# Start of attention with half the input projected, and the second layer's gate carried with the routed rows

## The diff under test

Front: blocks 0 to 3 are projected and split as before. The input of blocks 4 to 7 is loaded at once into memory of its own. Their projections go through two other PSUM banks, blocks 4 and 5 ahead of the row maxima and 6 and 7 between the first ten of them; ScalarE takes q and k with their bias, GpSimd makes the first rest and the third part, VectorE only v. SyncE loads quad 0 once blocks 0 and 1 are stored, and the waits of TensorE, VectorE and ScalarE for all blocks are gone or moved behind the first maxima. The split q lies in `mixed` instead of `xa`.

End: a scattered row has one more word, the gate of its slot, copied in by GpSimd ahead of the scatter, which so waits for the whole routing. VectorE multiplies each of the 71 output tiles by the gates. At the end VectorE makes two plain sums of 128 x 512 for each block, and GpSimd none. ScalarE's loop over the expert tiles is unrolled by 8 instead of 2.

```diff
@@ -44,7 +44,7 @@
 FC = FF // P
 W1C = FF + FC
 SHARED = 2
-ROW = D + 1
+ROW = D + 2
 PAD_TILES = 24
 DUMP = 2 * TOKENS
 SLOTS = (1, 2)
...
@@ -263,6 +264,7 @@
         v_quad = [m.rearrange("p (k h c) -> p k h c", h=GROUP, c=VPAD) for m in v_mem]
         probs = xa[:, 0:TOKENS].rearrange("p (s u n) -> p s u n", u=2, n=BLOCK)
         half_max = [part(KT * GROUP * HALVES).rearrange("p (k h s) -> p k h s", k=KT, h=GROUP) for r in range(RING)]
+        x_late = [xa[:, n * BLOCK:(n + 1) * BLOCK] for n in range(BLOCKS - EARLY_BLOCKS)]
         row_max = [part(KT * GROUP).rearrange("p (k h) -> p k h", k=KT) for r in range(RING)]
         neg_max = [part(KT * GROUP).bitcast(BF16).rearrange("p (k s h) -> p k s h", k=KT, s=2) for r in range(RING)]
         max_store = [sb(f"max_store{r}", [P, BLOCK]) for r in range(RING)]
@@ -277,8 +279,8 @@
 
         SPLIT = 3 * BLOCK // 2
         split = [[m[:, p * SPLIT:(p + 1) * SPLIT].bitcast(BF16).rearrange("p (s n) -> p s n", s=3)
-                  for p in range(SPLITS)] for m in (xa, xb)]
-        one_rows = xa[0:MAX_ROWS, SPLITS * SPLIT:SPLITS * SPLIT + SEQ].bitcast(BF16)
+                  for p in range(SPLITS)] for m in (mixed, xb)]
+        one_rows = mixed[0:MAX_ROWS, SPLITS * SPLIT:SPLITS * SPLIT + SEQ].bitcast(BF16)
 
         taken[0] = 0
 
...
@@ -471,26 +478,31 @@
                 sp.wait_ge(v_made.sem, v_made.reuse(g))
                 sp.dma_start(blk_a[g % 2][:, :], xT[:, g * BLOCK:(g + 1) * BLOCK]).then_inc(x_in[g % 2].sem, 16)
 
-            X_AHEAD = 4
-            for g in range(X_AHEAD):
+            for g in range(2):
                 load_x(g)
-            for g in range(BLOCKS):
-                if g + X_AHEAD < BLOCKS:
-                    load_x(g + X_AHEAD)
+            sp.wait_ge(const_step, CONSTS)
+            for r in range(RING):
+                for at in (SPLIT_ROWS, TILE_ROWS + SPLIT_ROWS):
+                    sp.dma_start(k_rows[r][at:at + MAX_ROWS, :, :],
+                                 one_rows.rearrange("p (t n) -> p t n", t=2)).then_inc(ones_in, 16)
+            for n, memory in enumerate(x_late):
+                g = EARLY_BLOCKS + n
+                sp.dma_start(memory, xT[:, g * BLOCK:(g + 1) * BLOCK]).then_inc(x_late_in, 16)
+            for g in range(2, EARLY_BLOCKS):
+                load_x(g)
+            store_split(0)
+            store_split(1)
+            for p in range(2):
+                sp.wait_ge(split_out[p].sem, split_out[p].done(0))
+            load_quad(0, 0)
+            for g in range(2, 6):
                 store_split(g)
-                if g == BLOCKS - 3:
-                    sp.wait_ge(const_step, CONSTS)
-                    for r in range(RING):
-                        for at in (SPLIT_ROWS, TILE_ROWS + SPLIT_ROWS):
-                            sp.dma_start(k_rows[r][at:at + MAX_ROWS, :, :],
-                                         one_rows.rearrange("p (t n) -> p t n", t=2)).then_inc(ones_in, 16)
-                    for p in range(2):
-                        sp.wait_ge(split_out[p].sem, split_out[p].done(0))
-                    load_quad(0, 0)
             load_quad(1, 1)
+            for g in range(6, BLOCKS):
+                store_split(g)
+            load_max(0, 0, 0)
             for stored in split_out:
                 sp.wait_ge(stored.sem, stored.done(BLOCKS // SPLITS - 1))
-            load_max(0, 0, 0)
             attend(0, 0)
             with sp.Fori(0, 4) as j:
                 for first in (1, 2, 3):
...
@@ -613,14 +625,22 @@
             assert made[0] == CONSTS
 
 
-            with pool.Fori(0, BLOCKS // SPLITS) as j:
-                for p in range(SPLITS):
-                    g = SPLITS * j + p
-                    for n, rest in ((0, blk_d), (1, blk_e)):
-                        pool.wait_ge(mid_ready[n].sem, mid_ready[n].done(g))
-                        nc.gpsimd.tensor_tensor(split[n][p][:, 2, :], rest[p % 2][:, :], split[n][p][:, 1, :],
-                                                ALU.subtract).then_inc(lo_ready[n].sem, 1)
-
+            def split_low(g):
+                for n, rest in ((0, blk_d), (1, blk_e)):
+                    pool.wait_ge(mid_ready[n].sem, mid_ready[n].done(g))
+                    nc.gpsimd.tensor_tensor(split[n][g % SPLITS][:, 2, :], rest[g % 2][:, :], split[n][g % SPLITS][:, 1, :],
+                                            ALU.subtract).then_inc(lo_ready[n].sem, 1)
+
+            def split_rest(g):
+                for n, (whole, rest) in enumerate(((blk_b, blk_d), (blk_c, blk_e))):
+                    pool.wait_ge(hi_ready[n].sem, hi_ready[n].done(g))
+                    pool.wait_ge(lo_ready[n].sem, lo_ready[n].reuse(g))
+                    pool.sem_inc(waited[1], 1)
+                    nc.gpsimd.tensor_tensor(rest[g % 2][:, :], whole[g % 2][:, :], split[n][g % SPLITS][:, 0, :], ALU.subtract)\
+                        .then_inc(late_rest[n].sem, 1)
+
+            for g in range(EARLY_BLOCKS):
+                split_low(g)
 
             def stage_v(i, r):
                 nc.gpsimd.tensor_copy(v_quad[r][:, :, :, 0:HD],
...
@@ -647,10 +667,15 @@
                 if more:
                     part_max(i + 1, (r + 1) % RING, 0)
 
+            for g in range(EARLY_BLOCKS, BLOCKS + 1):
+                if g < BLOCKS:
+                    split_rest(g)
+                if g > EARLY_BLOCKS:
+                    split_low(g - 1)
             pool.wait_ge(v_ready.sem, v_ready.done(BLOCKS - 1))
+            part_max(0, 0, 0)
             stage_v(0, 0)
             stage_v(1, 1)
-            part_max(0, 0, 0)
             attend(0, 0)
             with pool.Fori(0, 4) as j:
                 for first in (1, 2, 3):
...
@@ -703,6 +728,8 @@
                         set_homes(s)
                     pool.wait_ge(home_set, 1 + s)
                     pool.sem_inc(waited[1], 1)
+                    nc.gpsimd.tensor_copy(xa_rows[:, :, D + 1], gate[s][:, :]).then_inc(gate_set, 1)
+                    pool.wait_ge(gate_set, 1 + s)
                     for t in range(TILES):
                         nc.gpsimd.indirect_dma_start(xs_d, bass.IndirectOffsetOnAxis(pos[s][:, t:t + 1].bitcast(U32), 0),
                                                      xa_rows[:, t, :], None).then_inc(scattered.sem, 16)
@@ -769,22 +796,9 @@
                 outer_products(n)
 
             pool.wait_ge(pad_zeroed, 16 * pads)
-            pool.wait_ge(route_step[1], PLACE_STEP[1])
+            pool.wait_ge(route_step[1], ROUTE_STEPS[1])
             scatter()
             store_experts()
-
-            for g in range(BLOCKS):
-                p = g % SET
-                pool.wait_ge(y_in[1][p].sem, y_in[1][p].done(g // SET))
-                pool.wait_ge(sy_kept.sem, sy_kept.done(max(g, EARLY_SHARED - 1)))
-                pool.wait_ge(normed[3].sem, normed[3].reuse(g))
-                pool.wait_ge(first_normed[3].sem, first_normed[3].reuse(g))
-                pool.sem_inc(waited[1], 1)
-                own = sum_b[p].rearrange("p (t d) -> p t d", d=D)
-                nc.gpsimd.tensor_tensor(own, yg[p][:, 0], gate[0][:, g * BT:(g + 1) * BT].unsqueeze(2).to_broadcast([P, BT, D]),
-                                        ALU.mult).then_inc(y_gated, 1)
-                pool.wait_ge(y_gated, 1 + g)
-                nc.gpsimd.tensor_tensor(sum_b[p], sum_b[p], shared_y[:, g * BLOCK:(g + 1) * BLOCK], ALU.add)                    .then_inc(y_step.sem, 1)
 
         @block.tensor
         def _(pe):
...
@@ -794,20 +808,42 @@
             pe.wait_ge(early_in, EARLY_IN)
 
 
-            with pe.Fori(0, BLOCKS // 2) as j:
-                for p in range(2):
-                    g = 2 * j + p
-                    pe.wait_ge(x_in[p].sem, x_in[p].done(j))
-                    pe.wait_ge(q_ready.sem, q_ready.reuse(g))
-                    mm(banks[p], wq_s[:, :], blk_a[p][:, :], start=True, stop=True).then_inc(q_made.sem, 1)
-                    pe.wait_ge(k_ready.sem, k_ready.reuse(g))
-                    mm(banks[2 + p], wk_s[:, :], blk_a[p][:, :], start=True, stop=True).then_inc(k_made.sem, 1)
-                    pe.wait_ge(v_ready.sem, v_ready.reuse(g))
-                    for t in range(BT):
-                        last = mm(banks[4 + p][:, t * D:(t + 1) * D], blk_a[p][:, t * P:(t + 1) * P], wv_s[:, :],
-                                  start=True, stop=True)
-                    last.then_inc(v_made.sem, 1)
-
+            def project_values(g, bank):
+                own = x_late[g - EARLY_BLOCKS] if g >= EARLY_BLOCKS else blk_a[g % 2]
+                for t in range(BT):
+                    last = mm(bank[:, t * D:(t + 1) * D], own[:, t * P:(t + 1) * P], wv_s[:, :], start=True, stop=True)
+                last.then_inc(v_made.sem, 1)
+
+            for g in range(EARLY_BLOCKS):
+                p = g % 2
+                pe.wait_ge(x_in[p].sem, x_in[p].done(g // 2))
+                pe.wait_ge(q_ready.sem, q_ready.reuse(g))
```

(168 more changed lines are left out.)

## The computation

```python
x = _layernorm(x + _L0_attn_ref(x, ...))        # q = (x Wq^T + bq) * SCALE; softmax(q k^T) v; Wo
x = _layernorm(x + _L0_ffn_ref(x, ...))         # top-1 of 8 experts
x = _layernorm(x + _L1_attn_ref(x, ...))        # causal linear attention
x = _layernorm(x + _L1_ffn_ref(x, ...))

def _L1_ffn_ref(x, rW, rb, W1, b1, W2, b2, sW1, sb1, sW2, sb2):
    ...
    gates = xf @ rW + rb
    topk_vals, topk_idx = jax.lax.top_k(gates, TOP_K)
    topk_probs = jax.nn.softmax(topk_vals, axis=-1)
    ...
    h = _gelu(jnp.einsum('td,edh->eth', xf, W1) + b1[:, None, :])
    y = jnp.einsum('eth,ehd->etd', h, W2) + b2[:, None, :]
    moe = jnp.einsum('te,etd->td', w, y)
    return (shared + moe).reshape(B, L, D)
```

## The kernel as it stood

| what | value |
|---|---|
| median of three runs | 1461.62 us |
| profiled execution: time, span | 1461.68 us, 1459.1 us |
| busy: PE, DVE, ACT, POOL | 85%, 72%, 59%, 26% of the span |
| TensorE busy, and clock, 40 to 50 us | 0.00 of 10 us, 0.53 |
| TensorE busy, and clock, 50 to 60 us | 2.74 of 10 us, 0.50 |
| last four stores of the split parts (blocks 6 and 7), issued | 49.84 to 52.66 us |
| first scores of attention | 84.84 us |
| last of the shared blocks ahead of the experts, DVE L1722 | 1253.20 us, 0.69 us long |
| TensorE busy, 1350 to 1400 us (experts of the second layer) | 47.73 of 50 us |
| VectorE busy, 1350 to 1400 us | 25.06 of 50 us |
| VectorE, bias added to one expert tile's output (L1605) | 291 ns each |
| last row scattered back issued / first load of the outputs issued | 1409.96 / 1412.65 us |
| VectorE, one sum of 128 x 512 f32 (L1367, L1722) | 0.68, 0.69 us |

### Its profile

One profiled execution on the slowest core, in us unless ns is written; L12 is line 12 of the kernel. 1 busy time (PEld: TensorE's weight loads), 2 busy tenths in 40 slices (PEclk: granted clock), 3 DMA queues, 4 the chain that ended last, 5 costly groups with the idle time before them and its releaser, 6 DMA issues.

```text
span 1459.1 us, 29896 instructions
## 1 busy us (share of the span) xinstructions
PE 1247.4 (85%) x9568; PEld 636.7 (44%) x9569; DVE 1051.6 (72%) x1840; ACT 864.8 (59%) x1427; POOL 386.0 (26%) x435
## 2 busy tenths in 40 slices
PE   6279999999999999999985888289997988899990
PEld 4022222222222222223244887145556433699970
DVE  7589999999999999999736343669997411345548
ACT  5158888888888888888873244432224434455553
POOL 5100000000000000000220577156760077344443
PEclk9579999999999999999996799589998899999995
DMA  5300000000000000004152112500000011122223
GB/s 166 116 23 23 21 13 17 23 23 23 23 23 18 12 19 23 23 24 172 59 124 66 33 51 50 197 1 0 1 0 1 4 53 49 54 62 61 64 87 116
DMA packets 53023, 70.06 MB, mean 48 GB/s; under 512 B 8142, under 2 KB 41167, under 8 KB 52411
## 3 DMA queue, kind: packets, MB, share of 16 engines
q1 hardware_dynamic: 44010, 49.57, 10.3%
q0 software_dynamic: 8048, 18.83, 4.7%
q10 hardware_dynamic: 864, 0.26, 0.1%
HBM read 41.64 MB, written 26.68 MB: 47 GB/s over the span
## 4 chain that ended last, share of the span: by engine, by line
PE 56%; ACT 15%; issue 11%; DVE 7%; POOL 7%; DMA 2%; SPq 1%; ACTq 1%; DVEq 1%; POOLq 0%
PE sums L849 14%; ACT xa L1193 11%; PE pair L819 7%; PE pair L872 7%; PE pair L1013 5%; PE pair L1024 4%; PE pair L1072 4%; PE pair L1106 3%; PE pair L1098 3%; POOL arena L763 3%; DVE arena L1377 2%; POOL arena L716 2%; ACT o_rows L1147 1%; PE turn L833 1%; DVE arena L1645 1%
## 5 line engine op out<-in xcount | busy, mean ns | idle before, releaser
L1377 DVE TENSOR_REDUCE arena<-pair 128x2 f32<-128x1024 f32 x512 | 610.5, 1221 | 47.9 <-PE pair L819 34.7
L1193 ACT ACTIVATE xa<-pair 128x1024 f32<-128x1024 f32 x512 | 519.7, 1022 | 110.6 <-PE pair L872 101.4
L849 PE MATMUL sums<-xa,arena 128*32 128x256 f32 x4096 | 327.8, 392 | 11.8 <-ACT o_rows L1147 9.4
L819 PE MATMUL pair<-arena 48*128 48x512 bf16 x1024 | 203.4, 395 | 46.1 <-DMA arena<-split_parts 19.9
L1264 ACT ACTIVATE arena<-pair,arena 128x128 f32<-128x128 f32 x440 | 125.8, 368 | 156.6 <-PE pair L1013 153.0
L872 PE MATMUL pair<-arena 50*128 50x512 bf16 x1024 | 200.7, 389 | 2.2 <-DVE arena L1377 1.7
L849 PEld LDWEIGHTS sums<-xa,arena 128*32 128x32 f32 x4096 | 80.9, 108 | 155.7 <-issue 145.8
L1013 PE MATMUL pair<-arena 128*128 128x128 f32 x880 | 125.3, 287 | 22.0 <-DVE arena L1601 15.3
L636 POOL CAST arena<-arena 128x16 bf16<-128x16 f32 x32 | 6.3, 196 | 510.5 <-DVE arena L1385 510.5
L872 PEld LDWEIGHTS pair<-arena 50*128 50x128 bf16 x1024 | 49.1, 92 | 198.0 <-issue 114.0
L1013 PEld LDWEIGHTS pair<-arena 128*128 128x128 f32 x880 | 109.9, 196 | 33.1 <-DVE arena L1601 18.4
(11 more groups left out here) (225 smaller groups left out, 1383.3 us busy)
## 6 DMA issues: line engine op xcount, KB each, us to landing
arena<-split_parts SPq DMA_DIRECT2D x64, 96.0 KB
arena<-routed_outputs SPq DMA_DIRECT2D x24, 256.0 KB, 3.1
sorted_rows<-xb POOLq DMA_DIRECT2D x3, 1548.0 KB, 11.9
arena<-sorted_rows SPq DMA_DIRECT2D x72, 64.5 KB
w_s<-in_w SPq DMA_DIRECT2D x2, 2064.0 KB, 7.7
arena<-split_parts SPq DMA_DIRECT2D x64, 64.0 KB
w_s<-in_w SPq DMA_DIRECT2D x2, 2048.0 KB, 12.5
split_parts<-xa SPq DMA_DIRECT2D x8, 384.0 KB, 3.8
```

The source lines that it names most:

```text
L819: last = mm(pairs[pair][:, u, :], q_rows[r][at, t, m * P:(m + 1) * P], k_rows[r][at, t, half * BLOCK:(half + 1) * BLOCK], start=True, stop ...
L849: last = mm(sums_bank[VPAD * h:VPAD * (h + 1), cols], v_quad[r][:, kt, h, :], probs[:, (2 * a + t) % 4, u, cols], start=kt == 0 and part = ...
L1193: nc.scalar.activation(probs[:, (2 * a + t) % 4, :, :].rearrange("p u n -> p (u n)"), pairs[score_pair(first, 2 * a + t)][:, :, :].rearran ...
L1377: nc.vector.tensor_reduce(half_max[r][:, m, 2 * t:2 * t + 2, half:half + 1], pairs[pair][:, :, :], AX.X, ALU.max, negate=True)\
```

## Timing with the edit

Run time went down by 1.0%.

The changed kernel takes 1445.8 us (median of 4 runs, 1444.15 to 1448.26) against 1461.31 us before (4 runs, 1459.88 to 1462.35). The ratio is 0.9895, with a 95% interval of 0.9882 to 0.9907: 15.5 us less, forecast were 17. The profiled execution has a span of 1443.5 us (1459.1 before), 15.6 us less, and it divides as follows.

The account below looks back on a forecast made before the run. The prediction took the middle as engine-bound, with TensorE 95% busy among the expert tiles, and changed two stretches outside it. Its terms, 12.5 + 7 - 0.5 - 2, gave about 17 us less: 1444.5 us, range 1438 to 1452.

Parts of the forecast that it names:

- The front: maxima from 41.7 us: Front: quad 0's loads start when block 1's store lands, about 27.5 us; first row maxima from 41.7 us, 14 us earlier.
- The front: 1.5 us lost among the maxima: Front, between first maxima and first scores: two reads of v, 0.7 us each, fall among the maxima; no large new wait.
- "Net 12.5 us" from the front: Front: maxima 14 us earlier, less the reads of v among them, leave a net gain of 12.5 us.
- The end: 7 us: Output end: two 0.68 us sums replace four products, start 2.5 us earlier; blocks at 3.15 us each; saves about 7 us.
- The later scatter of the rows: 0.5 us: Second layer's scatter: waits for gates and copies twice, 3.7 us in all, mostly hidden by the shared blocks; 0.5 us lost.
- The product on the tiles: 2 us at most: Expert tiles: 0.3 us more each on VectorE, half idle while TensorE is 95% busy; 2 us lost at most.

## Review

### Why the prediction was right, and where it was off

The kernel went from 1461.31 to 1445.8 us, ratio 0.9895 (0.9882 to 0.9907); 1444.5 us was forecast, in a range of 1438 to 1452. The main cause is the earlier load of the first quad, the 12 loads that bring the split q and k of blocks 0 and 1 back from DRAM: with these loads moved two blocks sooner in SyncE's order, the six writes of ones that they follow (3.84 us of the queue) moved to the start, and nothing else, the kernel took 1451.49 us, 9.8 us less than before. The second cause is the end: the gates carried with the rows and the plain sums alone gave 1455.69 us, 5.6 us less. Both together, without splitting the batch, took 1447.28 us, ratio 0.9909 (0.989 to 0.9929).

- **The front: maxima from 41.7 us.** TensorE's row maxima, the first work of attention, began at 39.33 us, against 55.75 us before. The mechanism was the one named: the data of blocks 0 and 1 lay ready while SyncE worked through the stores of later blocks. The loads went out at 25.19 us and not at 27.5, since block 1's last store was issued 1 us sooner than before and was waited for over 2.7 us and not 4; from there 14.1 us passed to the first maxima, as forecast.
- **The front: 1.5 us lost among the maxima.** Mis-sized: 3.5 us (32.6 us from first maxima to first scores, 29.1 before). I counted two reads of v by VectorE, 0.7 us each, and left out that TensorE's projections of blocks 6 and 7 hold up its maxima in the same queue: q and k of block 6 took 2.08 and 1.92 us, at a granted clock of 0.50 (1.2 GHz), and VectorE stood idle for 1.62 us after them. Together with the early start that gave 12.9 us at the first scores, where 12.5 were forecast: two errors that cancelled, which is luck.
- **"Net 12.5 us" from the front.** This step failed behind the first scores: at the end of attention 9.4 us were left. TensorE stopped once, in the last turn of its attention loop, for 1.46 us without a wait, and some 1 us later its clock fell to 0.50 of full for about 6 us. No row of the kernel before shows this, and it hangs on how the instructions ahead of the loop are written: with TensorE's projections merely written out in the kernel with the moved load, the trace's lead fell from 10.3 to 4.5 us at the same place, and with the loop kept it stayed at 10.7 (1453.06 and 1451.49 us, intervals that overlap). What the stop costs varies with the clock: in the trace without the product on the tiles it was as long, the clock stayed at 1.00, and 2.0 us were lost instead of 4.2. The deferred blocks themselves did little: first scores stood at 71.5 to 73.1 us in the three traces with half the batch deferred and at 73.5 to 74.6 us in the three with the moved load and no block deferred.
- **The end: 7 us.** It was 8.6 us (46.45 us from the first load of the outputs before, 37.87 after). VectorE no longer waits for GpSimd, so it starts 2.5 us sooner behind the first load, and two sums of 0.69 us replace four products that took 1.13 us alone and 3.0 to 3.7 us beside GpSimd, 6.2 us less over the eight blocks. The period of a block that I laid out at 3.15 us was 3.08 us.
- **The later scatter of the rows: 0.5 us.** Nothing: the first expert tile was still released by the shared blocks.
- **The product on the tiles: 2 us at most.** Mis-sized: 4.1 us. Half an engine's time free is an average. Once in four tiles VectorE reads the next experts' numbers, which leaves it 0.8 or 1.2 to 1.3 us without work, and behind the longer of these pauses, once in eight tiles, the added operation makes TensorE wait longer for the next tile's rows: 4.7 us in 130 us, against 1.6 us before and 2.5 us without the product; without the product the experts took 158.9 us instead of 163.0. Somewhat more than half of the 4.1 us shows as longer busy time of TensorE, 151.2 against 148.8 us with the same number of matmuls, and not as waits.
- **Not forecast: 2.0 us gained between attention and the experts.** In the mixing stage of layer two the granted clock stood at the lower level for other stretches than before (0.58 from 1115 to 1120 us before, 1.00 in the same part of the stage after). Nothing in the change explains it; over the eight traces the stretch from attention to the experts took 504.0 to 507.5 us, and with the front alone it was longer than before. I take it as a matter of when the clock fell, and no run settles it.

By the traces the sum is 12.9 - 3.6 + 2.0 - 4.3 + 8.6 = 15.6 us; the total came close to 17 us because two missed costs (the attention stage, 3.6; the tiles, 2.3 more than forecast) met two missed gains (the end, 1.6; the mixing stage, 2.0). The mechanisms of the two main gains were right; that the sum came so close is in part luck.

### What to carry to other kernels

When an engine waits for a load whose data has long been ready, look first at what stands ahead of the load in its issuing queue: moving it there, with six writes out of its way, was worth 9.8 of 15.5 us, with none of the changed buffers, banks and waits of the larger rewrite. An operation added to an engine that is half idle is to be priced at the steps where that engine is late (here one in eight), not by its average. And compare the lead at many points along the run, not at the end alone: one stop of 1.5 us, far from the edit, took back 2.0 to 5.9 us in the traces that have it.

### What was not expected of the hardware

- TensorE's stop in quad 12. It came in all four traces with the projections ahead of the attention loop written out and in no other, always near 616 to 622 us, in the last turn of the loop; 1.46 to 1.99 us idle. The granted clock behind it differs from trace to trace, and the loss with it: 2.0 us lost where it stayed at 1.00, 3.3 us where it was below 1.00 for some 4 us (the front alone), 4.2 us for some 7 us (the whole change), 5.9 us for some 11 us (the moved load with the projections written out). That it is a wait for instructions is a reading, not shown: the transfers of the instruction queue around it did not tell the kernels with it from those without. The Trainium skill (Runtime: NRT & Kernel Launch, Instruction fetch mechanics) says that the instructions are fetched in blocks of 256 ahead of use and that a taken branch out of the two current blocks stalls until its block has come; no run here shows the blocks, and what moving the loop by a few instructions would do was not tried.
- The 12 loads of quad 0 take 7.8 to 8.0 us of SyncE's queue in all eight traces, some 0.65 us each, and those of quad 1 7.7 to 9.0 us, so a queue's order is a schedule of its own. In the change GpSimd had the last part of q of block 2 ready at 28.9 us, and its store went out at 33.0 us, behind the loads of quad 0.
